# Local attention layers: keys and values without zero blocks, heads on two row tiles, a new order of steps

## The chip, the cores and the metric

The kernel runs on all 8 NeuronCores of one Trainium2 chip, each core on its own: half of one of four sequences. The metric is device time in microseconds (us) of the slowest core. The engines of a core are named as in the profile: PE (TensorE; PEld its weight loads), DVE (VectorE), ACT (ScalarE), POOL (GpSimd) and SP (which here only issues DMAs).

## The reference, cut to what matters

The first part is a delta-rule attention layer, untouched by the change. The second is six layers of windowed attention, each with a gated feed-forward layer. Every one of them does this (16 heads of 64 channels, windows of 32 tokens, f32 throughout):

```python
def attn_layer(x, Wqkv, qs, ksc, Wo):
    q, k, v = jnp.split(x @ Wqkv, 3, -1)           # then split into 16 heads
    q = l2norm(q) * qs
    k = l2norm(k) * ksc
    q = q * cos * scale + rotate_half(q) * sin * scale
    k = k * cos * inv + rotate_half(k) * sin * inv
    # local attention: a window of 32 queries sees its own 32 keys and the 32 before them
    sim = jnp.einsum('bhwie,bhwje->bhwij', bq, bk2) * QK_SCALE
    attn = softmax(where(mask, -max, sim))
    out = jnp.einsum('bhwij,bhwje->bhwie', attn, bv2)
    return out.transpose(0, 2, 1, 3).reshape(b, n, INNER) @ Wo

def ffn_layer(x, g, bln, W1, b1, W2, b2):
    xn = layernorm(x) * g + bln
    a, gate = jnp.split(xn @ W1 + b1, 2, -1)
    return a * gelu(gate) @ W2 + b2

for i in range(6):
    x = attn_layer(shift_tokens(x), ...) + x
    x = ffn_layer(shift_tokens(x), ...) + x
```

## The kernel before, in words

`local_layers` computes these six layers. A core has 5 tiles of 128 tokens (`MT`), so there are 30 tiles (`TILES`), each worked on in two half steps of 8 heads (`s`, 60 in all, `NIT`). All engines run the same software pipeline: a loop over `g`, in which each step function is called for half step `g` plus a fixed distance (`half(scores, g)`, `half(values, g - 2)`), or once per tile (`whole(...)`). The order of the calls inside the loop, one list for each engine, is written out by hand; engines execute in order and meet only at semaphores.

One half step on PE: three projections (`project`, L1619: keys, queries and values, each 128x512, into PSUM banks p[0] and p[1] in turn); four turns, that is transposes of 4 blocks of 128x128 through the one bank `turn_bank` (rotated keys and queries, L1637; the exponents of the scores, L1668, "probs"; the attention output, L1689, "att"); `scores` and `values`; and `output`, 4 of a tile's 8 products with Wo (L1700), into p[3]. Once per tile there are `centre`, `variance`, `gates`, `linear` and `down` of the feed-forward layer, all in p[5].

`scores` (L1646) first writes the mask with one bf16 product of 512 columns (L1652), then adds 16 products (L1659): 4 pairs of heads by 4 windows. The two heads of a pair lie one above the other in the partitions. The stationary operand is a window of queries of both heads (128 rows x 32 columns), the moving one the keys of both, 128 columns: in `kx` the first head's keys stand in partitions 0 to 63 with zeros below, the second's in 64 to 127 with zeros above. So 4 windows occupy the 4 column groups of the array at the same time, half of the rows meet zeros, and all scores land in p[4]. `values` (L1680) has the same form with `v2` and 130 columns. An f32 product of this kind is two MATMUL records and two LDWEIGHTS records. The blocks of zeros are set once, by POOL, before the local layers.

The turned keys leave `turn_bank` in two parts: ACT copies partitions 0 to 63 (`take_keys`, L1797), DVE 64 to 127 (`take_keys`, L1957, with a semaphore of its own, `high_taken`). ACT also takes queries (L1805), probs (L1812), att (L1819) and values (L1777), squares the projections (L1764), and computes exponents, inverse norms and GELU, this last between two loads of a function table (L1841, L1849). DVE rotates keys and queries (L1927), sums the squares (L1944), and does the maximum and the subtraction of the softmax (L1963, L1967), the division (L1972, L1976), the residual (L1982) and the elementwise part of the feed-forward layer. POOL adds the two rotated parts (L1874), scales by the inverse norm (L1883), and makes the next layer's rotary tables (L1905). SP copies each half step's values from `v_tok` to `v2` by DMA, 10 copies per half step, and loads the weights of a later layer.

## Time and profile before

| what | value |
|---|---|
| median of 3 runs (lowest, highest) | 901.93 us (900.4, 901.97) |
| the profiled execution | 907.35 us |
| its span, slowest core (core 0) | 905.6 us |
| the other seven cores | 885.2 to 899.1 us |
| busy, share of the span | PE 91%, PEld 65%, DVE 73%, ACT 62%, POOL 44% |
| local layers, of the span | about 317 us to 897 us |

The page gives a profile of core 0. Busy time counts an engine as occupied from the start of an instruction to its (for PE: modelled) end, so a PE that is busy all the time can still run its instructions closer together or further apart; for PE the distance between two starts is what to read. The granted clock is a share of 2.4 GHz: 1.00 is 2.4 GHz, 0.50 is 1.2 GHz. In the local layers one tile follows another in the same pattern, so the period of one tile is the number to look for.

### The profile page before, as it was taken

What the parts mean: (1) busy time and instruction counts of PE and PEld (TensorE: products, weight loads), DVE (VectorE), ACT (ScalarE), POOL (GpSimd) and SP (SyncE); (2) the same over time, 40 slices, a digit from 0 to 9 for tenths busy, and PEclk for the clock granted to TensorE, in tenths of its full rate; (3) what the DMA queues carried; (4) which work ended last, traced back from release to release, by engine and by line L of the source; (5) the groups of instructions that cost most, each with busy time, mean ns of one, the idle gap of its engine ahead of it and who ended that gap; (6) DMA issues with size and microseconds to landing.
All of it is one profiled execution on the core that took longest, in us unless ns stands there. A gap on an engine that the chain in (4) does not pass through costs nothing. (4 is left out here: it accounts for less than half of the span.)

```text
span 905.6 us, 23700 instructions; the slowest of 8 cores (885.2 to 905.6 us)
## 1 busy us (share of the span) xinstructions
PE 820.4 (91%) x8999; PEld 591.8 (65%) x8999; DVE 660.2 (73%) x1301; ACT 558.7 (62%) x1169; POOL 402.2 (44%) x438
## 2 busy tenths in 40 slices
PE   4795699898699779999999999999999999999984
PEld 2495585585587435776777677777766777776763
DVE  1837635828762468888888888888887888888743
ACT  2545524348342346777777777777776777777763
POOL 2641505346413166555554655465544645454400
PEclk9868577759759999999999999999999999999996
DMA  3002100001102152252225222532252222222210
GB/s 94 1 1 53 21 2 0 1 1 36 38 2 94 63 165 49 67 177 64 59 63 172 68 61 62 166 72 67 58 170 65 56 65 57 66 52 63 63 42 14
DMA packets 57168, 56.37 MB, mean 62 GB/s; under 512 B 22880, under 2 KB 55392, under 8 KB 56288
## 3 DMA queue, kind: packets, MB, share of 16 engines
q1 hardware_dynamic: 57056, 54.86, 22.7%
q8 instruction: 72, 1.18, 0.6%
q14 instruction: 40, 0.33, 0.1%
HBM read 21.10 MB, written 1.90 MB: 25 GB/s over the span
## 5 line engine op out<-in xcount | busy, mean ns | idle before, releaser
L1874 POOL TENSOR_TENSOR turn<-prod 128x512 f32<-128x512 f32 x120 | 152.8, 1274 | 250.2 <-DVE prod L1927 250.0
L1927 DVE TENSOR_TENSOR prod<-banks,tt_tabs 128x1024 f32<-128x1024 f32 x120 | 146.2, 1220 | 31.0 <-PE banks L1619 28.1
L1883 POOL TENSOR_TENSOR turn<-turn,rs 128x512 f32<-128x512 f32 x120 | 122.8, 1046 | 6.1 <-ACT rs L1788 6.1
L1619 PE MATMUL banks<-w2s,y 128*128 128x512 f32 x240 | 124.2, 599 | 0.0
L1637 PEld LDWEIGHTS banks<-msk,turn 128*128 128x128 f32 x480 | 56.5, 142 | 46.1 <-issue 39.9
L1944 DVE TENSOR_REDUCE ss<-sq 128x8 f32<-128x512 f32 x120 | 81.6, 683 | 2.8
L1637 PE MATMUL banks<-msk,turn 128*128 128x128 f32 x480 | 74.9, 279 | 6.0 <-POOL turn L1883 4.2
L1680 PEld LDWEIGHTS banks<-pre_v,pt 128*32 128x32 f32 x1920 | 49.9, 108 | 43.1 <-ACT ot L1819 22.0
L1764 ACT ACTIVATE sq<-banks 128x512 f32<-128x512 f32 x120 | 69.6, 580 | 6.5 <-DVE prod L1927 6.5
L1805 ACT ACTIVATE qt<-banks 128x512 f32<-128x512 f32 x60 | 35.9, 598 | 54.8 <-PE banks L1637 54.8
L1680 PE MATMUL banks<-pre_v,pt 128*32 128x130 f32 x1920 | 66.3, 277 | 0.0
L1619 PE MATMUL banks<-act_room,y 128*128 128x512 f32 x120 | 62.9, 610 | 2.3 <-DVE y L2009 1.7
L1659 PE MATMUL banks<-at_kx,qt 128*32 128x128 f32 x1920 | 64.9, 276 | 0.0
L1659 PEld LDWEIGHTS banks<-at_kx,qt 128*32 128x32 f32 x1920 | 48.8, 109 | 19.8 <-issue 19.8
L1322 DVE SCALAR_TENSOR_TENSOR pre_v<-banks,cw,pre_v 128x509 f32<-128x509 f32 (+1 forms) x84 | 49.1, 652 | 7.3 <-ACT pre_v L913 7.0
L1797 ACT ACTIVATE at_kx<-banks 64x512 f32<-64x512 f32 x60 | 35.1, 586 | 28.9 <-PE banks L1637 28.9
L1957 DVE COPY at_kx<-banks 64x512 f32<-64x512 f32 x60 | 41.7, 694 | 13.0 <-PE banks L1637 12.0
L1963 DVE TENSOR_REDUCE mx<-banks 128x8 f32<-128x512 f32 x60 | 41.2, 687 | 8.8 <-PE banks L1659 6.1
L627 PE MATMUL banks<-xn,w1s 128*128 128x512 f32 (+2 forms) x56 | 39.1, 816 | 9.0 <-DVE pre_v L1322 9.0
L1812 ACT ACTIVATE pt<-banks 128x512 f32<-128x512 f32 x60 | 35.9, 598 | 15.0 <-PE banks L1668 14.9
L1700 PE MATMUL banks<-ot,w2s 128*128 128x128 f32 x320 | 42.6, 276 | 1.5 <-ACT ot L1819 1.5
L1976 DVE TENSOR_TENSOR att<-banks,rc 128x512 f32<-128x512 f32 x60 | 41.5, 692 | 2.1
(237 smaller groups left out, 1768.6 us busy)
## 6 DMA issues: line engine op xcount, KB each, us to landing
pre_v<-v_tok SPq DMA_DIRECT2D x360, 65.0 KB, 2.1
w2s<-in_weights SPq DMA_DIRECT2D x4, 2713.5 KB, 11.7
pre_v<-v_tok SPq DMA_DIRECT2D x236, 32.5 KB, 1.9
act_room<-in_weights SPq DMA_DIRECT2D x1, 2713.5 KB, 13.6
act_room<-in_weights SPq DMA_DIRECT2D x1, 2048.0 KB, 8.6
w1s<-in_w SPq DMA_DIRECT2D x1, 966.0 KB, 7.3
lower<-pre_v SPq DMA_DIRECT2D x12, 64.0 KB, 1.8
sub_a<-lower SPq DMA_DIRECT2D x4, 192.0 KB, 3.0
```

Source lines behind the costliest of these rows:

```text
L1322: ins = v.scalar_tensor_tensor(dst, p[n % 4][0:m, first:tap + C - (KS - 1)], cw[0:m, n, tap:tap + 1], dst, ALU.mult, ALU.add)
L1619: pe.matmul(a_bank(n), shifted(y, t), w[t // MT % WSLOTS][:, at:at + 512], start=True, stop=True).then_inc(proj_done, 1)
L1637: last = pe.transpose(turn_bank[:, i * P:(i + 1) * P], src[:, i * P:(i + 1) * P], ident)
L1659: last = pe.matmul(sc[n * WIN:(n + 1) * WIN, i * P:(i + 1) * P], qt[:, j, n * WIN:(n + 1) * WIN], keys, start=False, stop=True, skip_group ...
L1680: last = pe.matmul(pv[n * WIN:(n + 1) * WIN, i // 2, i % 2 * 2:i % 2 * 2 + 2, :], pt[:, s % 2, i, n * WIN:(n + 1) * WIN], v2[:, h, n, :, i ...
L1700: last = pe.matmul(out_bank, w[t // MT % WSLOTS][:, at:at + P], ot[:, s % 3, i, :], start=(h == 0 and i == 0), stop=(h == 1 and i == UP - 1))
L1764: a.activation(sq[:, r % 2, :, :].rearrange("p h d -> p (h d)"), a_bank(3 * s + kind), ACT.Square)\
L1874: gp.tensor_tensor(turn[:, r % ROTS, :, :].rearrange(halves, s=2), prod[:, r % 2, 0, :, :].rearrange(halves, s=2), prod[:, r % 2, 1, :, :] ...
L1883: gp.tensor_tensor(turn[:, r % ROTS, :, :], turn[:, r % ROTS, :, :], along(rs[:, s % 2, kind, :], DH), ALU.mult).then_inc(rot_done, 1)
L1927: v.tensor_tensor(prod[:, r % 2, :, :, :], a_bank(n).rearrange("p (h d) -> p h d", h=HU).unsqueeze(1) .to_broadcast([P, 2, HU, DH]), tabs[ ...
L1944: v.tensor_reduce(ss[:, s % 2, kind, :], sq[:, r % 2, :, :], AX.X, ALU.add).then_inc(red_done, 1)
L1957: v.tensor_copy(kx[HI, s % 2 * UP:(s % 2 + 1) * UP, 1, at:at + NW, :], turn_bank[HI, :].rearrange("p (i n k) -> p i n k", i=UP, n=NW))\
```

## The change

The keys and values lie without zeros: `kx` and `v2` lose their dimension `x`, and each head of a pair has its own products, of 64 rows x 32 columns with 64 (65) moving columns. A burst thus has 32 products, not 16. The upper head (rows `LO`) writes one PSUM bank, the lower (`HI`) another: scores go to banks 3 and 4, as values went to 6 and 7. The mask is written by two products of 256 columns, one per bank. ACT takes all turned keys in one copy; DVE's copy and `high_taken` are gone. `output` runs once per tile with its 8 products, and its result joins the rotation of banks p[0] and p[1] (`FLATS`, `flat_free`), which has 7 users per tile in place of 6; `ot` has 4 slots. All four lists of steps have a new order. In PE's, `values` follows `scores` directly. At the end of the diff stand the four loops over `g`: PE, ACT, POOL, DVE (of ACT and DVE the lines after the change).

```diff
+KEYS, QUERIES, VALUES, OUT = range(4)
-TURNS = ((A_TURN, -3), (K_TURN, 0), (Q_TURN, 0), (P_TURN, -1))
+TURNS = ((Q_TURN, 0), (P_TURN, -1), (A_TURN, -2), (K_TURN, 1))
+FLATS = ((OUT, -4), (VALUES, 1), (KEYS, 2), (QUERIES, 2))
...
-    turn_bank, out_bank, sc, ffn_bank = p[2], p[3][:, 0:P], p[4], p[5]
-    sc_in = sc.rearrange("p (e n) -> p e n", e=HU)
+    turn_bank, sc, ffn_bank = p[2], banks[:, 3:5, 0:UP * 2 * WIN].rearrange("p x (i n) -> p x i n", i=UP), p[5]
...
+                def flat_free(kind, s):
+                    n = flat_at[kind, s]
+                    if n >= 2:
+                        before, at = flats[n - 2]
+                        if before == VALUES:
+                            pe.wait_ge(v_taken, at + 1)
+                        elif before == OUT:
+                            pe.wait_ge(res_done, at + 2)
+                        else:
+                            pe.wait_ge(sq_done, 2 * at + before + 1)
...
-                    pe.matmul(sc_in, idb[:], kmask[:, min(t % MT, 1):min(t % MT, 1) + 1, :]
-                              .to_broadcast([P, HU, 2 * WIN]), start=True, stop=False, skip_group_check=True)
+                    for x in range(2):
+                        pe.matmul(sc[:, x, :, :], idb[:], kmask[:, min(t % MT, 1):min(t % MT, 1) + 1, :]
+                                  .to_broadcast([P, UP, 2 * WIN]), start=True, stop=False, skip_group_check=True)
                     for i in range(UP):
                         j = h * UP + i
-                        for n in range(NW):
...
+                        for x, r in enumerate((LO, HI)):
+                            for n in range(NW):
+                                at = t % 2 * NW + n
+                                keys = kx[r, j, at - 1:at + 1, :] if at else kx[r, j, RING - 1::1 - RING, :]
+                                last = pe.matmul(sc[n * WIN:(n + 1) * WIN, x, i, :],
+                                                 qt[r, j, n * WIN:(n + 1) * WIN], keys,
+                                                 start=False, stop=True, skip_group_check=True)
...
+                        for x, r in enumerate((LO, HI)):
+                            for n in range(NW):
+                                last = pe.matmul(pv[n * WIN:(n + 1) * WIN, x, i, :],
+                                                 pt[r, s % 2, i, n * WIN:(n + 1) * WIN], v2[r, h, n, i, :],
+                                                 start=True, stop=True, skip_group_check=True)
...
                 for g in range(FIRST, LAST):
-                    whole(gates, g - 6)
-                    half(turn_att, g - 3)
+                    whole(output, g - 4)
+                    half(project_values, g + 1)
+                    whole(linear, g - 6)
+                    half(turn_queries, g)
+                    whole(variance, g - 5)
+                    half(project_keys, g + 2)
+                    whole(down, g - 6)
+                    half(turn_probs, g - 1)
                     half(project_queries, g + 2)
                     for _ in range(OCCUPIED_FIRST.get(g, 0)):
                         keep_busy(pe, p[3], msk)
-                    half(values, g - 2)
-                    whole(linear, g - 6)
-                    half(turn_keys, g)
-                    half(output, g - 3)
-                    whole(down, g - 6)
-                    half(project_values, g + 2)
-                    half(turn_queries, g)
-                    half(project_keys, g + 3)
+                    half(turn_att, g - 2)
+                    half(scores, g)
+                    half(values, g - 1)
+                    half(turn_keys, g + 1)
                     whole(centre, g - 4)
-                    half(turn_probs, g - 1)
-                    half(scores, g)
-                    whole(variance, g - 4)
+                    whole(gates, g - 5)
...
                 for g in range(FIRST, LAST):
+                    half(square_keys, g + 2)
+                    half(square_queries, g + 2)
+                    half(take_keys, g + 1)
+                    whole(norm_squares, g - 4)
+                    whole(gelu, g - 5)
+                    half(exponents, g)
+                    half(take_queries, g + 1)
                     half(take_values, g + 2)
...
                     whole(inverse_deviation, g - 4)
+                    half(take_probs, g)
                     half(inverse_norms, g + 2)
...
+                    half(take_att, g - 1)
...
                 for g in range(FIRST, LAST):
-                    half(swapped_queries, g + 2)
-                    half(scale_keys, g + 1)
-                    half(scale_queries, g + 1)
+                    half(scale_keys, g + 2)
+                    half(scale_queries, g + 2)
                     half(swapped_keys, g + 3)
+                    half(swapped_queries, g + 3)
                     half(next_table, g + 3)
...
                 for g in range(FIRST, LAST):
+                    whole(gated, g - 6)
+                    half(rotate_keys, g + 2)
+                    whole(layer_out, g - 6)
+                    half(rotate_queries, g + 2)
+                    whole(normed, g - 5)
+                    half(shifted_scores, g)
+                    half(normalise, g - 1)
                     half(sum_keys, g + 2)
+                    whole(residual, g - 3)
                     half(sum_queries, g + 2)
```

## Rows read from the trace of the kernel before

**Rows 1.** Windows: stretch, us, busy (x) PE, PEld, DVE, ACT, POOL, clock, DMA, GB/s.
```profile
601.34:619.59 18.25, 18.25 (x214) 12.98 (x213) 15.95 (x28) 13.89 (x28) 10.32 (x11) 1.00 0.25 60
...
340.00:880.00 540.00, 532.09 (x6235) 378.51 (x6235) 458.71 (x779) 401.57 (x808) 273.42 (x251) 1.00 0.30 80
```

**Rows 2.** All waits of PE, 420 to 800 us: total, times, longest.
```profile
PE banks L1700 <- issue: 2.2, 1, 2.2
```

**Rows 3.** Timeline of PE in one tile: start, us to end, instruction.
```profile
601.34 0.60 PE L1637 MATMUL banks<-msk,turn 128*128 128x128 f32 x4
601.78 1.02 PE L1619 MATMUL banks<-act_room,y 128*128 128x512 f32 x2
602.64 0.38 PE L1708 MATMUL banks<-y,msk 128*128 128x128 f32 x2
...
603.29 0.38 PE L1652 MATMUL banks<-kmask,idb 128*128 128x512 bf16 x1
603.60 1.08 PE L1659 MATMUL banks<-at_kx,qt 128*32 128x128 f32 x32
604.62 0.49 PE L1712 MATMUL banks<-xsq,msk 128*128 128x128 f32 x2
...
605.38 1.02 PE L1619 MATMUL banks<-act_room,y 128*128 128x512 f32 x2
606.33 1.10 PE L1680 MATMUL banks<-pre_v,pt 128*32 128x130 f32 x32
607.36 0.66 PE L1637 MATMUL banks<-msk,turn 128*128 128x128 f32 x4
```

**Rows 4.** Windows on L1659 alone: PE, then PEld instructions begun by then; clock.
```profile
603.59:603.63 0.04, 0.03 (x4) 0.03 (x4) 1.00 0.34 104
603.59:603.70 0.11, 0.10 (x4) 0.10 (x8) 1.00 0.68 170
603.59:603.76 0.17, 0.16 (x8) 0.16 (x12) 1.00 0.91 214
```

**Rows 5.** Timeline of PE, two bursts of 32-row products in the delta layer.
```profile
93.91 1.48 PE L702 MATMUL banks<-at_kx 32*32 32x16 f32 x96 [7.61 <-DVE at_kx L1412]
95.18 1.48 PE L739 MATMUL banks<-at_kx,pre_v 32*32 32x16 f32 x93
97.81 0.23 PE L739 MATMUL banks<-at_kx,pre_v 32*32 32x16 f32 x2 [1.15 <-issue]
```

**Rows 6.** Windows on L702 alone, deep in its burst; columns as in rows 4.
```profile
94.80:94.85 0.05, 0.05 (x18) 0.05 (x14) 0.50 0.00 0
94.80:94.88 0.08, 0.08 (x22) 0.08 (x18) 0.50 0.00 0
```

**Rows 7.** Lines L745 and L750, 262 to 266 us: ns min/median/max, first and last start.
```profile
L745 PE MATMUL banks<-pre_v,at_kx x24: 236/236/257, 263.4 to 264.8; 32*32 32x32 f32 x24
...
L750 PE MATMUL banks<-at_kx,pre_v x48: 236/236/257, 263.7 to 265.1; 32*32 32x32 f32 x48
```

**Rows 8.** Groups of instructions by form: busy us, mean ns | idle before.
```profile
L601 PEld LDWEIGHTS banks<-msk,at_kx 128*128 128x128 f32 x96 | 21.3, 332 | 0.9 <-issue 0.8
...
L1957 DVE COPY at_kx<-banks 64x512 f32<-64x512 f32 x41 | 28.5, 694 | 7.8 <-PE banks L1637 7.2
...
L1797 ACT ACTIVATE at_kx<-banks 64x512 f32<-64x512 f32 x41 | 24.0, 585 | 14.8 <-PE banks L1637 14.8
L1805 ACT ACTIVATE qt<-banks 128x512 f32<-128x512 f32 x41 | 24.5, 598 | 40.1 <-PE banks L1637 40.1
```

**Rows 9.** Timeline of ACT, the GELU of one tile.
```profile
612.27 1.28 ACT L1841 ACT_TABLE_LOAD   x1
613.74 0.88 ACT L1847 ACTIVATE hid<-banks,w2s 128x128 f32<-128x128 f32 x3 [0.19 <-PE banks L1717]
614.63 1.28 ACT L1849 ACT_TABLE_LOAD   x1
```

**Rows 10.** Timeline, the start of the local layers.
```profile
329.01 0.64 POOL L1905 TENSOR_TENSOR tt_tabs<-act_room,w2s 128x256 f32<-128x256 f32 x1 [3.70 <-DMA w2s<-in_weights]
331.93 0.66 PE L1637 MATMUL banks<-msk,turn 128*128 128x128 f32 x4 [4.16 <-POOL turn L1883]
```

**Rows 11.** Timeline, output of the last tile's second half step.
```profile
884.34 1.16 PE L1700 MATMUL banks<-ot,w2s 128*128 128x128 f32 x8 [0.98 <-ACT ot L1819]
```

More of the change, by code:

```diff
@@ L1554, in whole, with flat_bank @@
                 step(t)
-        def a_bank(n):
-            return p[n % 2]
+        flats = [(kind, g + ahead) for g in range(FIRST, LAST) for kind, ahead in FLATS
+                 if 0 <= g + ahead < NIT and (kind != OUT or (g + ahead) % 2 == 0)]
+        flat_at = {flat: n for n, flat in enumerate(flats)}
+        def flat_bank(kind, s):
+            return p[flat_at[kind, s] % 2]
         with nc.Block(no_gpsimd_drain=True) as block:
@@ L1610, in project @@
                         weights_of(t // MT)
-                    if n >= 2:
-                        before, what = divmod(n - 2, 3)
-                        if what < 2:
-                            pe.wait_ge(sq_done, 2 * before + what + 1)
-                        else:
-                            pe.wait_ge(v_taken, before + 1)
+                    flat_free(kind, s)
                     at = (W_K, W_Q, W_V)[kind] + h * 512
-                    pe.matmul(a_bank(n), shifted(y, t), w[t // MT % WSLOTS][:, at:at + 512],
+                    pe.matmul(flat_bank(kind, s), shifted(y, t), w[t // MT % WSLOTS][:, at:at + 512],
                               start=True, stop=True).then_inc(proj_done, 1)
@@ L1678, in values @@
                     for i in range(UP):
-                        for n in range(NW):
-                            last = pe.matmul(pv[n * WIN:(n + 1) * WIN, i // 2, i % 2 * 2:i % 2 * 2 + 2, :],
-                                             pt[:, s % 2, i, n * WIN:(n + 1) * WIN], v2[:, h, n, :, i, :],
-                                             start=True, stop=True, skip_group_check=True)
+                        for x, r in enumerate((LO, HI)):
[3 more added lines that the diff above has]
+                                                 start=True, stop=True, skip_group_check=True)
                     last.then_inc(pv_done, 1)
@@ L1691, in turn_att, with output @@
                     last.then_inc(t_done, 1)
-                def output(s):
-                    t, h = s // 2, s % 2
-                    pe.wait_ge(t_taken, turn_at[A_TURN, s] + 1)
-                    if h == 0 and t:
-                        pe.wait_ge(res_done, 2 * t)
-                    for i in range(UP):
-                        at = W_O + (h * UP + i) * P
-                        last = pe.matmul(out_bank, w[t // MT % WSLOTS][:, at:at + P], ot[:, s % 3, i, :],
-                                         start=(h == 0 and i == 0), stop=(h == 1 and i == UP - 1))
+                def output(t):
+                    pe.wait_ge(t_taken, turn_at[A_TURN, 2 * t + 1] + 1)
+                    flat_free(OUT, 2 * t)
+                    for j in range(NP2):
+                        at = W_O + j * P
+                        last = pe.matmul(flat_bank(OUT, 2 * t)[:, 0:P], w[t // MT % WSLOTS][:, at:at + P],
+                                         ot[:, (2 * t + j // UP) % OTS, j % UP, :],
+                                         start=(j == 0), stop=(j == NP2 - 1))
                     last.then_inc(o_done, 1)
@@ L1763, in square @@
                         a.wait_ge(red_done, r - 1)
[L1764 removed]
+                    a.activation(sq[:, r % 2, :, :].rearrange("p h d -> p (h d)"), flat_bank(kind, s), ACT.Square)\
                         .then_inc(sq_done, 1)
@@ L1796, in take_keys @@
                     pairs = slice(s % 2 * UP, (s % 2 + 1) * UP)
-                    a.activation(kx[LO, pairs, 0, at:at + NW, :],
-                                 turn_bank[LO, :].rearrange("p (i n k) -> p i n k", i=UP, n=NW), ACT.Copy)\
+                    a.activation(kx[:, pairs, at:at + NW, :],
+                                 turn_bank.rearrange("p (i n k) -> p i n k", i=UP, n=NW), ACT.Copy)\
                         .then_inc(t_taken, 1)
@@ L1975, in normalise @@
                         v.wait_ge(t_done, turn_at[A_TURN, s - 2] + 1)
-                    v.tensor_tensor(att[:, s % 2, :, :].rearrange("p (k e) n -> p k e n", k=2), pv[:, :, :, 0:DH],
+                    v.tensor_tensor(att[:, s % 2, :, :].rearrange(heads_apart, x=2), pv[:, :, :, 0:DH],
                                     rc[:].unsqueeze(3).to_broadcast([P, 2, UP, DH]), ALU.mult).then_inc(att_done, 1)
                 def residual(t):
-                    v.wait_ge(o_done, 2 * t + 2)
+                    v.wait_ge(o_done, t + 1)
                     for rows in (LO, HI):
-                        v.tensor_tensor(own(y1, t, rows), out_bank[rows, :], own(y, t, rows), ALU.add)\
+                        v.tensor_tensor(own(y1, t, rows), flat_bank(OUT, 2 * t)[rows, 0:P], own(y, t, rows), ALU.add)\
                             .then_inc(res_done, 1)
```

80 lines of the change are left out of this document (24 added, 56 removed).

## The prediction

> **What bounds the kernel now.** I read the windows first. One tile of the local layers takes 18.25 us, and in it PE is busy 18.25 us, DVE 15.95, ACT 13.89, POOL 10.32, at a granted clock of 1.00, which is 2.4 GHz [rows 1]. The stretch from 340 to 880 us holds 540 / 18.25 = 29.6 such tiles. PE's waits come next: in 380 us of these layers PE had one idle stretch, 2.2 us [rows 2]. So PE sets the period. Busy time alone can hide slack, so I then read the distances between starts in PE's timeline [rows 3]: a turn takes 0.44 us (601.34 to 601.78), a projection 0.86 (601.78 to 602.64). Back to back, a tile needs 6 projections (5.16 us), 8 turns (3.5), 16 records of output (a turn's four records take 0.44, so about 0.11 each: 1.75), 22 such records of the feed-forward layer (2.4), and, twice, the bursts of scores and values with the mask. The latter, per half step [rows 3]: mask 0.31 (603.29 to 603.60), scores 1.02 (603.60 to 604.62), entry into values 0.09 (605.38 + 0.86 to 606.33), values 1.03 (606.33 to 607.36), together 2.45. The sum is 5.16 + 3.5 + 1.75 + 2.4 + 4.90 = 17.7; at most 0.5 us of 18.25 is waiting or start-up. A gain must come from PE's own work, and the bursts, 4.90 us of a tile, are what the change touches.
>
> **Scores and values.** Before, a burst is 32 MATMUL records. After, it is 64, each with half the columns, on 8 places of the array (2 row groups by 4 column groups). What does a record cost? Bound by the array: today 4 records stream together, 0.107 us each (256 columns' worth of cycles for 128 f32 columns), or 26.7 ns apart; 8 places with 0.053 us each give 6.7 ns apart. Bound by issue: the fine windows show 4 MATMULs begun by 603.63, none more until 603.70, 4 more by 603.76, while 8 weight loads had begun by 603.70 [rows 4]. So today's pairs start in clusters: four within about 0.03 us, then a pause until their place is free. Issue does not set today's 26 ns. Deep in a burst of 96 pairs it looks the same: 4 begin between 94.85 and 94.88 [rows 6], although the average there is (1.48 - 0.21) / 95 = 13.4 ns [rows 5], at half clock. Lastly, L745 and L750 share a row group and lie in different column groups; 72 records of 53 ns (64 cycles at 1.2 GHz) in 1.7 us [rows 7] are 24 ns apart, so neighbours on the same rows do run side by side. No row shows two row groups below each other in one column group at the same time. The ends are therefore 6.7 ns (all 8 run together, issue as in the clusters) and 26 ns (each pair keeps today's distance). I take 6.7 to 7: the clusters are the same instructions at the same clock, the other rows only averages with another limit.
>
> At 6.7 ns, per half step: mask 0.31 (the same 512 columns, in two), scores 64 x 0.0067 = 0.43, values 0.43 directly behind, the last record's 0.05, and 0.10 for the change of tiling at the end (the entry is in the mask's 0.31). That is 1.32 against 2.45, so 1.13 less, 2.26 per tile. Of this about 0.2 per half step is the change of tiling and the tail that the adjacency of scores and values saves.
>
> The Trainium skill (TensorE: Matmul & The Clock Gate, Part 1) says that start-to-start never drops below about 25 ns however small the product is. By it 128 pairs would take 3.2 us and the change would lose; rows 5 contradict it at 13.4 ns, for tiles of several places, so I don't sum by it. TensorEngine Tiling (Array Packing) of the same skill, Gotcha 1, says that different row tiles write different PSUM banks and cannot access one bank simultaneously; the change gives them banks of their own, and by this page 6.7 ns is open. No row here shows it.
>
> **The rest of PE.** Output: same 16 records per tile. Turns and projections: same. So PE's period is 18.25 - 2.26 = 15.99, with today's waits kept.
>
> **DVE** loses 2 copies of 0.694 per tile [rows 8]: 15.95 - 1.39 = 14.56 busy. Today that copy is hidden behind PE and its removal alone is worth 0 to the 0.5 us of waiting; with PE at 16 it is needed, as 15.95 busy with gaps between 28 instructions would not fit. **ACT** takes 128 partitions in place of 64: 598 against 585 ns [rows 8], +0.03 per tile, 13.9 busy, hidden. POOL and SP: same count of instructions and DMAs (10 copies of values per half step, now asked for one step earlier, since values run one step earlier; same bytes). POOL's 10.3 fits.
>
> **The new order** I laid out by hand with PE's distances. The even step begins with output (0 to 1.75), then turn of queries at 3.4, keys' projection 3.8, turn of probs 5.3, queries' projection 5.8, turn of att 6.6, scores 7.4, values 7.8, turn of keys 8.5; the odd step follows at 9.1 and ends with gates at 15.8. Three places are tight. (a) ACT's GELU with its two table loads takes 612.27 to 615.91, 3.6 us [rows 9]. It starts after the odd step's keys are taken, about 15.9, and its values are there at 18.1; linear wants them at 15.8 + 2.6 = 18.4. (b) In the odd step ACT must take queries, values, two small steps of the layer norm and probs between the turn of queries and the turn of att, 2.4 us on PE; it needs about 2.5. (c) POOL's scaled keys are ready about 0.2 before their turn. Residual needs the last step's output (2.0 after its start) and must free the bank by 3.8: DVE does it by 2.8. Wrong by a little, each costs a tenth or two. I add 0.2: 16.2 us per tile. Bounds: 15.8 (today's waits vanish) to 16.9 (two of these late by 0.4).
>
> **Ends of the stage.** Today POOL waits 3.70 us for the second layer's weights before it can scale the first keys, and PE 4.16 [rows 10]; the new order scales before it makes that table. Between 0 and -4, since later work meets the same wait; I take -2. The last tile's output now does all 8 products at the end: 8 records more, 884.34 to 885.34 minus latency, +0.9 [rows 11]. POOL clears half as much before the stage, which is behind other work: 0. Instruction supply: a dense burst once ran dry for 1.15 us after some 190 pairs [rows 5], and rows 2 show one of 2.2 us. PE gets 120 x 32 = 3840 more pairs; bounds 0 to +6, I take +2.
>
> **Sum.** 29.6 x (18.25 - 16.2) = -60.7; -2 + 0.9 + 2 = +0.9; total -60. The profiled execution, 907.35, would be 847; the median of the runs, 901.93, lies 5.4 below it, and with the same shift of -60 it is 842.
>
> **Rivals.**
> *A half supply.* The pairs come 10 ns apart (between the cluster and the 13.4 of rows 5): 128 x 10 = 1.28, with mask and tail 1.74, saves 0.71 per half step, 1.42 per tile: 29.6 x 1.22 (0.2 for tight places) = -36: 866. For it: only averages of 13.4 are shown over a long burst. Against: there the array, at half clock, explains the 13.4.
> *Row groups don't overlap.* Records of one column group go one after the other: 13.3 ns, 1.71 + 0.46 = 2.17, saves 0.28 (adjacency only), 0.56 per tile: 29.6 x 0.56 = -17: 885. Nothing in the trace excludes it.
> *Slower: a pair keeps its distance.* If the load of a place can't run while its column group streams, or each pair keeps today's 26 ns for another reason, 128 pairs take 3.33, with mask and tail 3.79 against 2.45: +2.7 per tile, +79: 981. With loads of 27 ns (L601: 128 columns 21.3 / 96 = 0.22 us at half clock [rows 8], so 32 columns 27 ns at full) in series with 53 ns of streaming in each column group it is 20 ns, 3.02: +0.57 per half step, +34: 936. The point from which it decides is (2.45 - 0.46) / 128 = 15.5 ns a pair. Against it stand rows 4, where loads run while the same rows stream, and rows 7. The skill's floor (same page and section as above) is a case of this; I give it 0.04 of the 0.12 below, since rows 5 speak against it, and its time here is that of 26 ns, 981.
> *The change does not do what it says.* PE's bursts stay equal because all is bound elsewhere: excluded by rows 1 and 2 except through the waits; within 0.2% then.
>
> **Chances.** Forecast (6.7 to 8 ns, 825 to 863) 0.60; half supply 0.11; no overlap 0.14; slower 0.12; no change 0.03. The range reaches from 828 over the first two and most of the third, to 886. Faster by over 0.2% 0.85, within 0.2% (1.8 us, what a measurement of this kernel can tell from none) 0.03, slower 0.12.
>
> **What would show it.** Scores and values with 3840 MATMUL records each, `64*32`; from the first scores to the turn of keys about 1.0 us (1.8 without overlap, 2.7 at 20 ns); clusters of eight starts. Tile period 16.2; DVE busy 14.6 of it, ACT 13.9; no L1957. Waits of PE for ACT in front of the turn of att and for POOL in front of the turn of keys, tenths each. It is wrong if the pair distance is over 10 ns, if PE waits over 0.5 us per tile, or if the clock falls in the local layers: PE is at 1.00 there [rows 1] and stays 97% busy, so I expect no change of it.

## The result, and the profile after

| | kernel before | changed kernel |
|---|---|---|
| median of the runs | 901.95 us | 936.46 us (928.87 to 938.62, 4 runs) |
| ratio, 95% interval | 1 | 1.0409 [1.0381, 1.0438] |
| profiled execution: span | 905.6 us | 935.7 us |
| local layers, first projection to the final sum's first turn | 317.31 to 899.30 | 319.03 to 929.38 |

The change makes the kernel 4.1% slower; the prediction had said 842 us, faster. Times here are medians over all executions of a run; ratios, and the time of a run that names one execution, leave out those in which the cores of one die ran longer at a lower granted clock. The first rows of the page of the changed kernel:

```profile
span 935.7 us, 31381 instructions; the slowest of 8 cores (907.3 to 935.7 us)
PE 798.6 (85%) x12899; PEld 596.7 (64%) x12899; DVE 613.1 (66%) x1241; ACT 557.1 (60%) x1169; POOL 395.6 (42%) x438
q8 instruction: 103, 1.69, 0.8%
```

Windows of the changed kernel, columns as in [rows 1]:

```profile
614.26:631.10 16.84, 16.84 (x345) 12.70 (x343) 14.32 (x25) 13.82 (x30) 9.86 (x10) 1.00 0.25 60
340.00:880.00 540.00, 488.07 (x9481) 362.41 (x9480) 397.98 (x685) 380.14 (x771) 265.12 (x248) 0.97 0.30 79
577.00:580.00 3.00, 1.15 (x112) 1.00 (x95) 1.67 (x3) 1.12 (x3) 3.00 (x4) 1.00 0.03 5
580.00:583.00 3.00, 1.86 (x8) 1.67 (x8) 1.52 (x4) 0.51 (x2) 0.83 (x1) 0.65 0.04 11
583.00:586.00 3.00, 3.00 (x12) 1.37 (x12) 0.56 (x1) 1.79 (x6) 0.00 (x0) 0.78 0.32 76
```

A tile in which nothing goes wrong takes 16.84 us, 1.41 us less than the 18.25 of [rows 1]. But over the whole stretch PE is busy 488.07 us of 540, where before it was 532.09 [rows 1]: it idles 52 us. Its waits in the changed kernel, 322 to 930 us and then 420 to 800 us (the stretch of [rows 2]); columns: total, times, longest:

```profile
PE banks L1694 <- issue: 50.7, 25, 4.7
PE banks L1649 <- issue: 1.0, 1, 1.0
PE banks L1631 <- issue: 1.0, 2, 0.5
PE banks L1712 <- issue: 0.6, 1, 0.6
...
PE banks L1694 <- issue: 32.9, 16, 4.7
```

"Issue" is time in which PE waited for nothing that the profile shows (below I call it a stall), and L1694 is the values' product. The timeline of PE, an undisturbed burst, one with a stall, and the stall behind which the clock fell:

```profile
619.59 0.38 PE L1664 MATMUL banks<-kmask,idb 128*128 128x256 bf16 x2
619.91 0.86 PE L1672 MATMUL banks<-at_kx,qt 64*32 64x64 f32 x64
620.57 0.85 PE L1694 MATMUL banks<-pre_v,pt 64*32 64x65 f32 x64
621.35 0.66 PE L1649 MATMUL banks<-msk,turn 128*128 128x128 f32 x4
...
421.85 0.70 PE L1694 MATMUL banks<-pre_v,pt 64*32 64x65 f32 x47
424.29 0.35 PE L1694 MATMUL banks<-pre_v,pt 64*32 64x65 f32 x17 [1.74 <-issue]
...
577.32 0.83 PE L1694 MATMUL banks<-pre_v,pt 64*32 64x65 f32 x63
581.14 0.26 PE L1694 MATMUL banks<-pre_v,pt 64*32 64x65 f32 x1 [2.99 <-issue]
```

Scores take 0.66 us (619.91 to 620.57) and values 0.78: 10.3 and 12.2 ns a pair of load and product, against 32 ns before for twice the work (1.02 / 32, [rows 3]). Both lie below the 13.3 ns that the prediction gave for row groups that follow one another. So row tiles do run together. But the burst of 128 pairs often stops in its second half for 1.4 to 2 us, at the longest 4.7. Where PE idled for 2.99 us, the granted clock, 1.00 until 580 us, is 0.65 and 0.78 in the next two windows: part of that time PE runs at the lower level, 1.2 GHz. It also fell behind some shorter stalls, as behind the one of 1.89 us that ended at 559.22:

```profile
560.50:563.50 3.00, 3.00 (x10) 1.86 (x10) 1.45 (x3) 1.46 (x4) 0.00 (x0) 0.50 0.25 60
```

**The account of the stage.** The stage is 28.4 us longer (610.35 against 581.99). From stage start to the first output that closes a tile it is 8.9 us shorter (354.80 - 319.03 against 362.00 - 317.31). From the last such output to the end it is 2.65 us longer (17.61 against 14.96). The 29 tile periods between take 34.6 us more (556.97 against 522.34). In these, an undisturbed tile's 1.41 us would have given 41 back, so 75 us are lost: some 50 are the stalls (53.3 by the waits above, less 2.6 ahead of the first output). At a mean clock of 0.97 over 540 us, some 16 us of full-speed time are missing behind them, if PE's work is taken to scale with the clock. The last 9 us are not broken down.

**Where a stall falls.** I counted MATMUL records from each stall to the next: 124 or 125, or 376, or 500, always close to 1, 3 or 4 times 125, and at the same records of the program on all eight cores. The page's row on the instructions' own DMA shows the block: 1.69 MB in 103 packets are 16.4 KB each, and PE's 7800 instructions more than before (12899 products against 8999, and as many loads) brought 31 packets more (72 before), one per 252. A spacing of 125 records is 250 instructions with the weight loads; the waits between them, which the profile does not count, would fill up the packet. The Trainium skill (Runtime: NRT & Kernel Launch, Instruction fetch mechanics) says the same of size, 16 KiB blocks of 256 instructions, and adds that crossing a block boundary is mostly hidden because dispatch is slower than the fill. In this trace the size agrees and the hiding does not hold in these bursts.

**The packets themselves.** The trace has a time for each packet of this queue, q8. The DMA view of the changed kernel, 421 to 423 us and then 578 to 580 (the row has 40 slices of 0.05 us and marks where a packet sets out; 4.2% of 16 engines for 2 us are 1.34 us of one; the 4 in the first row is a packet of another queue):

```profile
DMA  0000000009000000000400000000000000000000
q8 instruction: 1, 0.02, 4.2%
...
DMA  0000000009000000000000000000000000000000
q8 instruction: 1, 0.02, 4.0%
```

The first packet is under way from 421.49 to 422.84. PE ran dry at 422.55 and goes on at 424.29, 1.45 us after the landing. The same holds throughout: in the local layers of all the traces shown here, on all cores, 1201 stalls of over 0.6 us ended 1.1 to 1.7 us behind the landing of such a packet. The stall of 2.2 us of the kernel before [rows 2] is one of them, and its stall of 1.15 us in the delta layer [rows 5] ended 1.35 us behind one. In the changed kernel's local layers a packet takes 0.88 to 1.52 us. It mostly sets out 24 to 113 MATMUL records ahead of the first record that it brings, with a median near 70. In the four longest stalls it set out late, 0.31 to 2.22 us after PE had run dry.

### The profile page after: what moved, and what is told of

It is laid out like the page before. It is cut to its first block and busy times, and to the rows that moved or that the text cites. A ratio compares the mean times of both kernels' runs of the same rounds, so it can differ in the third digit from the quotient of the medians.

```text
span 935.7 us, 31381 instructions; the slowest of 8 cores (907.3 to 935.7 us)
## 1 busy us (share of the span) xinstructions
PE 798.6 (85%) x12899; PEld 596.7 (64%) x12899; DVE 613.1 (66%) x1241; ACT 557.1 (60%) x1169; POOL 395.6 (42%) x438
## 3 DMA queue, kind: packets, MB, share of 16 engines
q8 instruction: 103, 1.69, 0.8%
## 5 line engine op out<-in xcount | busy, mean ns | idle before, releaser
L1694 PE MATMUL banks<-pre_v,pt 64*32 64x65 f32 x3840 | 60.8, 229 | 50.9 <-issue 50.7
L1810 ACT ACTIVATE at_kx<-banks 128x512 f32<-128x512 f32 x60 | 35.8, 597 | 105.5 <-PE banks L1649 105.5
L1649 PE MATMUL banks<-msk,turn 128*128 128x128 f32 x480 | 81.1, 294 | 2.3 <-ACT at_kx L1810 1.1
L1694 PEld LDWEIGHTS banks<-pre_v,pt 64*32 64x32 f32 x3840 | 47.7, 106 | 52.4 <-issue 51.9
L1777 ACT ACTIVATE sq<-banks 128x512 f32<-128x512 f32 x120 | 65.3, 598 | 5.4 <-DVE prod L1940 5.4
L1703 PEld LDWEIGHTS banks<-msk,att 128*128 128x128 f32 x240 | 25.2, 140 | 44.2 <-issue 44.2
L1672 PE MATMUL banks<-at_kx,qt 64*32 64x64 f32 x3840 | 51.8, 224 | 0.0
L1672 PEld LDWEIGHTS banks<-at_kx,qt 64*32 64x32 f32 x3840 | 42.1, 105 | 12.6 <-issue 12.6
L1832 ACT ACTIVATE ot<-banks 128x512 f32<-128x512 f32 x60 | 35.9, 598 | 17.3 <-PE banks L1703 17.3
L1987 DVE TENSOR_TENSOR y<-banks,y 64x128 f32<-64x128 f32 x60 | 17.4, 290 | 41.8 <-PE banks L1712 40.8
## 6 DMA issues: line engine op xcount, KB each, us to landing
w2s<-in_weights SPq DMA_DIRECT2D x4, 2713.5 KB, 10.8
act_room<-in_weights SPq DMA_DIRECT2D x1, 2713.5 KB, 11.2
```

The source lines that it names most:

```text
L1649: last = pe.transpose(turn_bank[:, i * P:(i + 1) * P], src[:, i * P:(i + 1) * P], ident)
L1672: last = pe.matmul(sc[n * WIN:(n + 1) * WIN, x, i, :], qt[r, j, n * WIN:(n + 1) * WIN], keys, start=False, stop=True, skip_group_check=True)
L1694: last = pe.matmul(pv[n * WIN:(n + 1) * WIN, x, i, :], pt[r, s % 2, i, n * WIN:(n + 1) * WIN], v2[r, h, n, i, :], start=True, stop=True, s ...
L1777: a.activation(sq[:, r % 2, :, :].rearrange("p h d -> p (h d)"), flat_bank(kind, s), ACT.Square)\
```

## The experiments

The theory S (supply): PE's instructions arrive in blocks of 256, and a dense run of pairs uses them faster than they come, so PE stalls where a block ends deep in a run. Rivals: D, the stalls come from the data (the values' transfers, banks, VectorE); O, the new order of steps is slow in itself.

**Shifting the program by 30 records.** Fifteen one-column products of two records each, put ahead of the local layers:

```
+ for _ in range(15): one-column product into a bank not yet used
```

> The changed kernel with 15 products of one column (30 MATMUL and 30 LDWEIGHTS records) added once at the start of the local layers. Theory S (supply): PE's instructions arrive in blocks of 256 (two stalls of the changed kernel are always 124-125, 376 or 500 MATMUL records apart, that is 1, 3 or 4 blocks), and PE runs dry when a block ends inside the values' burst. Then every stall moves 30 records earlier in the kernel's own program: where 23 records of the burst were left there are 53, those that had over 34 left go out of the burst, others come in; number (25 in values' bursts) and time equal within 15% and 1%. Rival D (data): values' burst waits for something of its own, the DMA of v2, a PSUM bank or an engine. Then the stalls stay at the same records.

939.59 us in one execution. Every end of a block at which PE stalls moved by just these 30 records, and the values have 26 stalls (46.6 us) where they had 25 (50.7). The one at 424.29 above, with 47 pairs in front of it and 17 behind, is now:

```profile
422.47 0.96 PE L1694 MATMUL banks<-pre_v,pt 64*32 64x65 f32 x47 [1.92 <-issue]
```

with 17 in front and 47 behind. So a stall hangs on a place in the instruction stream, not on data: D falls.

**Something between scores and values.** The turn of keys (four full-array products, 0.6 us) put between the two:

```
  half(scores, g)
+ half(turn_keys, g + 1)
  half(values, g - 1)
- half(turn_keys, g + 1)
```

> The changed kernel with the turn of the next keys put between scores and values (PE's list alone). Theory S: the sequencer gets 0.44 us more for the same instructions, so stalls shrink by 0.3 to 0.4 us each (25 of them), but the change of tiling is paid twice more, 0.2 us per half step: 925 to 940 us. If only the length of an unbroken dense burst counts (128 pairs, half a block's worth over), the stalls nearly vanish: 885 to 895. Rival D: as many and as long stalls, 945 to 950 for the added changes of tiling.

933.12 us, ratio 1.0283 [1.0232, 1.0333], inside S's 925 to 940. The stalls in the values stay; 420 to 800 us, against 32.9 in 16 above:

```profile
PE banks L1694 <- issue: 26.8, 17, 3.1
```

All eight cores have 26 to 28 stalls of over 0.6 us from the start of the local layers on, against 24 to 28 in the changed kernel. So 64 pairs are not safe by their number: one turn of 0.6 us in front of them does not give the supply its time back. The median of the 25 in the values is 1.18 us, against some 1.7: the other work takes nearly its own 0.6 us off a stall, but does not remove it.

**Values in the old form.** 32 products on 128 rows with zero blocks, the scores as changed:

```
- for x, r in enumerate((LO, HI)):
-     for n in range(NW): pe.matmul(pv[.., x, i, :], pt[r, ..], v2[r, h, n, i, :])
+ for n in range(NW): pe.matmul(pv[.., i // 2, ..], pt[:, ..], v2[:, h, n, :, i, :])
```

> The changed kernel, with values' products alone in the form of before: 16 of 128 rows with v2's zero blocks and 130 columns. Scores stay split. Theory S: values' burst takes 0.2 us more per half step (+13 us), but asks for 32 pairs in 0.85 us, so it cannot run dry: no stalls of PE by issue (-56 us) and no loss of the clock behind them: tile period 17.2, 875 to 890 us. Rival D: stalls stay, 945 to 955.

898.16 us, ratio 0.9966 [0.9935, 0.9997], above my 875 to 890. An undisturbed tile takes 17.53 us, where I had expected 17.2, and the stalls do not vanish as I had expected of 32 pairs: they are fewer and shorter (10.5 us in 9 from 420 to 800 us, of 0.65 to 1.05 but for one of 3.3).

**The order alone.** Both forms as before, with zero blocks, in the new order; the copy of the upper keys, which that form needs, stands behind the key sums in VectorE's list:

```
+ half(sum_keys, g + 2); half(take_keys, g + 1)
```

> The new order of steps, the output in the projections' banks and the take-over once per tile, but keys and values both with zero blocks, as before, and DVE's copy of the keys. Theory S: no stalls by issue; PE needs per tile what it did before less two changes of tiling (0.4 us): period 17.9 to 18.2, 890 to 902 us. Rival O (the order is what costs): 915 us or more, PE waiting for ACT, DVE or POOL by name.

927.0 us, ratio 1.030 [1.027, 1.033], no stall on issue. This is the number that rival O gave, 915 or more with a wait by name: PE waits 1.22 us a tile for that copy. To see whether the wait comes from the copy's place alone, I moved the copy ahead of the key sums.

> The new order of steps alone, scores and values both in the old form with the zero blocks, and the copy of the keys standing ahead of the copy of the key sums in VectorE's list. Theory (the order of steps by itself costs PE nothing but the wait of 1.22 us a tile that the copy's place brought in): the wait shrinks to 0.5 us or less, the period of a tile to 17.9 to 18.5 us, no stall on instructions, the time 895 to 910. Rival (the new order itself loses time on another wait): the period stays near 19.1 and the time at 920 to 927.

907.1 us, ratio 1.0077 [1.0041, 1.0113]. From 420 to 800 us PE's only wait of weight is that for the copy, halved:

```profile
PE banks L1652 <- DVE at_kx L1971: 12.6, 20, 0.6
```

The period is 18.52 us, 17.9 without the wait. So O holds only with the copy behind the key sums: otherwise the order costs little by itself and has no stalls with 32-product bursts. This run also gives today's price of both old forms at full clock, side by side (scores 0.89, values 1.01):

```profile
608.50 1.08 PE L1674 MATMUL banks<-at_kx,qt 128*32 128x128 f32 x32
609.39 1.08 PE L1695 MATMUL banks<-pre_v,pt 128*32 128x130 f32 x32
610.40 0.66 PE L1652 MATMUL banks<-msk,turn 128*128 128x128 f32 x4
```

**The bursts apart.** The changed kernel with the values moved behind the projection of values, so that the longest run is 64 pairs:

```
  half(project_values, g + 1)
+ half(values, g - 2)
  ...
  half(scores, g)
- half(values, g - 1)
  (VectorE: normalise(g - 2) first in its list, in place of normalise(g - 1))
```

> The changed kernel with one thing moved: the values of a half step follow the projections of TensorE's list, and no longer stand right behind the scores of the next half, so that the 128 pairs of product and weight load are two bursts of 64 with dense 512-column products between them. Theory (a dense run of short instructions outpaces the supply of instructions, and only the end of a run of more than about 75 pairs runs dry): the supply recovers between the bursts, stalls on a block's end are few or none, the period of a tile is 16.8 to 17.0 us throughout, the granted clock stays at 1.00, and the time is 936 less some 56 us of stalls and of slow clock behind them: 864 to 880. Rival (every block of 256 instructions that ends anywhere in such a burst stalls, however long the burst): as many stalls as before or more, the time 915 or above. Rival 2 (the values' products themselves are what runs dry, for their weights' sake): the stalls go with the values to their new place, 925 to 945.

885.28 us, ratio 0.9822 [0.9774, 0.987]: faster than the changed kernel, and than the one before, though by 2% or not is open. In 340 to 880 us three stalls are left, all of them beside weight loads: 1.76 at 401.78, 2.36 at 577.02 (in scores), and 2.02 at 489.08. Both rivals fall, but the time missed my 864 to 880, since the period is 17.5 to 17.6 us and not 16.9. PE's timeline shows why:

```profile
676.77 1.02 PE L1631 MATMUL banks<-w2s,y 128*128 128x512 f32 x2
677.73 0.86 PE L1694 MATMUL banks<-pre_v,pt 64*32 64x65 f32 x64
678.52 0.93 PE L1730 MATMUL banks<-xn,act_room 128*128 128x128 f32 x6
679.28 0.60 PE L1649 MATMUL banks<-msk,turn 128*128 128x128 f32 x4
...
690.54 0.86 PE L1672 MATMUL banks<-at_kx,qt 64*32 64x64 f32 x64
691.33 0.66 PE L1649 MATMUL banks<-msk,turn 128*128 128x128 f32 x4
```

A pair of projections takes 0.96 before row-tiled values (676.77 to 677.73), 0.86 before a full-array product. Scores take 0.79 when a full-array product follows (0.90 in the other half step), 0.66 when values follow. The products right behind the values take 0.76 where they took 0.66 elsewhere, and a turn right behind a burst 0.49 where it took 0.44. So the way into row tiles costs about 0.1, and the way out 0.2 to 0.3: 0.13 or 0.24 in the burst's last distance and 0.05 to 0.1 in the product behind. The order apart has two more of each in a tile: +0.20 at the entries, +0.37 in the scores, +0.15 behind the bursts, together 0.7 us.

**Fewer bytes beside the blocks.** The changed kernel with the weights of layers 3 to 5 loaded for 8 columns only (these layers compute with what is in the buffers):

```
- sp.dma_start(w[load % WSLOTS][:, :], weights[load])
+ cols = slice(0, WCOLS if load < WSLOTS else 8)
+ sp.dma_start(w[load % WSLOTS][:, cols], weights[load][:, cols])
```

> The changed kernel, with the weights of layers 3 to 5 loaded for 8 columns only, so that these layers compute with weights left in the buffers (the output is not the reference's); every instruction is as before, only the bytes of these transfers are gone. Theory (a block of instructions comes by the same DMA engines as the weights, and waits behind them): the longest stalls in the values, 4.7 us near 500, 2.1 near 591 and 3.7 near 698, shrink to 1.6 to 1.9 us, the stalls that stand beside no weight load stay, and the time is 8 to 12 us under the changed kernel's: 924 to 928. Rival (the long stalls have another cause, the transfers of x or of the output among them): they stay and the time is 933 to 939.

927.58 us, as expected. Behind 420 us no stall is over 2.04 us any more, where the changed kernel has five from 2.1 to 4.7; the number of stalls stays. From 420 to 800 us (the values' product is L1695 here):

```profile
PE banks L1695 <- issue: 26.9, 16, 2.0
```

So a block that comes while 2713.5 KB of weights are on their way waits for them, as at 500.67 (4.71 us) and 698.37 (3.71). The packets say so too: the weights were asked for at 485.91 and 685.90, and the packets set out at 498.17 and 695.82, 2.2 and 1.2 us after PE had run dry. One does not fit by its place: the 2.99 us at 581.14 have DMA at 0.03 beside them (the window above), and here 1.62 are left of them. Its packet too set out late, at 578.47, 0.31 us after PE had run dry, but what held it is open.

**Values first.** The scores split, the values in the old form, and these ahead of the scores:

```
  half(mask, g)
+ half(values, g - 1)
+ half(scores, g)
```

> The kernel with the scores split in two row tiles and the values in the old form, but with the values of the half before ahead of the scores, so that the 32 slower products stand first and the 64 fast pairs last in the burst. Theory (what runs dry is the instructions issued soon after a dense run of pairs): with dense projections of 512 columns behind the 64 pairs the next block has time to come, stalls are few, the period 17.5 us throughout and the time 878 to 888. Rival (a block's end stalls wherever it falls behind 64 pairs or inside them): as the kernel with the order the other way, 893 to 905.

892.05 us, ratio 0.9886 [0.9836, 0.9936], between my two theories' ranges. Stalls are as many as the other way round (9.7 us in 10 from 420 to 800 us). The first of my reasons, that it is the work behind the burst that gives the supply its time, is not borne out: what stands ahead counts. In a run of 32 slow and 64 fast pairs, blocks that end 51 to 61 pairs into the fast ones stall for 0.8 to 1.4 us; those that end at 45 or less do not.

**Weights in pieces.** The bursts apart, and the weights of layers 2 to 5 in eight transfers of some 340 KB, one a half step:

```
+ over, piece = divmod(s - 8, LU)
+ sp.wait_ge(w_loaded, loaded(over + 2, piece))
+ sp.dma_start(w[..][:, PIECES[piece]], weights[..][:, PIECES[piece]])
```

> The kernel with the bursts apart, with the weights of layers 2 to 5 loaded in eight transfers of some 340 KB, one each half step, and no longer in one of 2713.5 KB. Theory (the three stalls that are left, 1.76, 2.02 and 2.36 us at 401.78, 489.08 and 577.02, come from blocks of instructions that wait behind a weight load): they go, the clock stays at 1.00 behind them, the period is 17.5 to 17.6 us throughout, and the time is 4 to 10 us under that kernel's 885: 875 to 881. Rival (they stay wherever a block ends in a burst while any transfer runs, or the pieces disturb the transfers of the values): 884 to 892.

876.54 us, ratio 0.973 [0.9694, 0.9765]: the fastest, and within my 875 to 881. PE has no stall on issue of over 0.3 us in the steady part, and none of over 0.6 us in the local layers of any core:

```profile
420.00:800.00 380.00, 379.37 (x7377) 272.33 (x7362) 310.26 (x541) 302.57 (x606) 203.88 (x189) 1.00 0.35 88
```

**The bursts apart, values in the old form.**

> The scores split, the values in the old form of 32 products, and the values apart from the scores, behind the projections: runs of 64 pairs and of 32. Theory (only a run of more than some 80 pairs runs dry): no stall but beside a weight load. The values' 32 pairs last 1.01 us where the split form takes 0.79, but no drain of row tiles is paid on their side, so the period is 17.6 to 17.9 us and the time 884 to 895. Rival (the order apart costs nothing and the split form of the values nothing either): as the kernel with both split, 880 to 885.

891.01 us, ratio 0.9895 [0.984, 0.995]. One stall (2.2 us, beside a weight load). The period is 18.0 to 18.1, above my 17.6 to 17.9: the split values are worth about 0.25 us a half step even with their changes of tiling, and the rival falls.

**A run of 128 pairs of values alone.**

```
- for i in range(UP):
+ for i in [*range(UP), *range(UP)]:
```

> The kernel with the bursts apart, with every product of the values issued twice over (the second time with the same result), so that the values are a run of 128 pairs by themselves and the scores stay at 64. Theory (the length of the dense run decides, not what it computes, nor that scores and values stand together): the stalls come back, at blocks that end more than about 80 pairs into the run, 20 to 28 of them of 1.4 to 2.0 us; 60 bursts more at 0.7 us are 42 to 47 us, the stalls and the clock behind them 35 to 55: 960 to 990. Rival (it takes scores and values together, or the waits between them): no stalls but the three, and 925 to 935.

One execution, 955.88 us with a span of 954.1. The stalls are back, without the scores in the run. Waits of PE, 340 to 900 us:

```profile
PE banks L1694 <- issue: 18.1, 21, 2.2
PE banks L1730 <- issue: 3.5, 1, 3.5
PE banks L1631 <- issue: 2.8, 2, 1.7
```

Their number fits (24), their mean of 1.0 us is below my 1.4 to 2.0, and the time is 4 us under my range. So it takes neither the scores nor their neighbourhood to the values; a long run does it. But the place of a block's end alone does not decide: of the 21 ends that fall 79 or more pairs into the run here, 11 stall for over 0.4 us, six for less, and four (at 80, 86, 94 and 96 pairs) not at all.

**The new forms in the old order.** There scores and values stand apart, as in [rows 3]; the output keeps its turn in the projection banks.

```
  (all four lists as before the change; whole(output, g - 4) in place of half(output, g - 3);
   FLATS = ((QUERIES, 2), (OUT, -4), (VALUES, 2), (KEYS, 3)))
```

> The forms of the changed kernel (no zero blocks, two row tiles and banks, the output in the projection banks) in the old order of steps, in which four full-array steps stand between the scores and the values on one side and six on the other. Theory (the forms are good, and what costs is the new order's run of scores and values, 128 pairs long): few stalls on instructions, those beside weight loads, all under 1 us otherwise; TensorE's own work a tile is 17.4 to 17.7 us as with the bursts apart, and the time 880 to 892, below the kernel before. Rival 1 (the forms by themselves bring the stalls, in any order): 20 or more stalls, 915 to 940. Rival 2 (no stalls, but the output's turn in the projection banks makes TensorE wait for VectorE once a tile by 0.5 to 1 us): 893 to 908.

912.04 us, ratio 1.0148 [1.0085, 1.0211]. Issue stalls in 420 to 800 us are 3 (4.1 us in all, the longest 2.6), which rules out rival 1. But the time is above even rival 2's: the period is 18.39 us, with a wait of 0.4 us a tile, for ScalarE and not VectorE,

```profile
624.15 2.02 PE L1712 MATMUL banks<-ot,w2s 128*128 128x128 f32 x16 [0.39 <-ACT sq L1777]
```

and the rest in distances a little longer than elsewhere (the two turns from 623.14 to 624.15 among them). So in this order the forms gain nothing although the stalls are few; what each of the small distances costs, and whether the output's place in those banks is behind them, I did not separate.

> The same in the old order, with the weights of layers 2 to 5 in eight transfers each. Theory: 5 to 9 us under the run with whole transfers, as between the two kernels with the bursts apart: 873 to 885. Rival (the gaps of the old order are too short and the stalls are not of the weights' making): within 3 us of it.

906.78 us, ratio 1.0066 [1.0029, 1.0103]: 5.3 us less, as expected of the pieces, but far from 873 to 885, since the run with whole transfers had missed its own range.

**What the counts say together.** In the changed kernel, the shifted one and the one with small loads (the first and the last have the same program, so their ends fall at the same places) I placed every end of a block by the records between stalls (those between two stalls by equal spacing, so to within one or two pairs):

```
end of a block falls                        ends   with a stall
within the scores' 64 pairs                  91     0
first 15 pairs of the values                 18     6 (three of them 3.7 to 4.7, beside a load)
pairs 15 to 18 of the values                  5     4
pairs 19 to 63 of the values                 65     65 (0.97 to 4.71, median 1.73)
```

The other three of the 18 stand at 339 to 371 us, at the busy start of the stage. Later than that and away from loads, in these three runs a block that ends less than some 79 pairs into a dense run is there in time, and one that ends later is not. It is a step, not a slope: at pair 21 and at pair 61 the stall is about equally long. The packets show why. In the changed kernel's stalls, the four longest apart, the packet sets out 28 to 105 records ahead, 68 in the median, takes about 1.1 us, and PE goes on 1.4 us behind its landing: together 2.5 us, of which 68 pairs in a dense run cover only some 0.8. The rest, 1.7, is the stall. Where full-array products stand among those records they last longer, and most blocks come in time, but not all: of the 16 ends that fall on the first ten records behind the run, 11 stall, for 0.50 to 3.62 us.

## Why the prediction was wrong

**PE sets the period:** held. **Mask, scores, values at 6.7 ns a pair:** the mechanism held (row tiles overlap), the size did not. The first 25 pairs of an undisturbed burst do come 7 to 8 ns apart, the next 13 take 0.20 us, 15 ns apart; windows on the scores' line alone (PE, then PEld instructions begun):

```profile
619.91:620.10 0.19, 0.19 (x25) 0.19 (x33) 1.00 0.00 0
619.91:620.30 0.39, 0.39 (x38) 0.39 (x42) 1.00 0.00 0
```

I read the distance of the array's cluster from four to eight pairs and used it for 128. The mean is 11.3 ns ((0.66 + 0.78) / 128), over the 10 ns at which I had said that I would be wrong. That is the rival "half supply" in the bursts: mask, scores, values 0.31 + 0.66 + 0.78 = 1.75 where that rival had 1.74 and my forecast 1.32. The 13.4 ns of a long burst [rows 5], which I put down to half clock, was the better guide. The floor of 25 ns of the Trainium skill (TensorE: Matmul & The Clock Gate, Part 1) does not hold for these products in separate tiles, at 11.3 ns, as [rows 5] had said at 13.4.

**0.2 us a tile for tight places:** not needed; period 16.84 against the rival's 18.25 - 1.42 = 16.83. DVE 14.32 and ACT 13.82 busy in that tile, predicted 14.56 and 13.9. **Start -2:** 8.9 us with the different phase of the first output, a miss to the good side beyond the bound of -4. **Tail +0.9:** 2.65.

**Instruction supply +2, bounds 0 to +6:** this is the step that failed and turned the sign. It measured 53.3 us of stalls and about 16 us of slower clock. Without it the stage would have been some 40 us shorter than the old one and not 28 longer. Counted from the kernel before that is about 861, from the changed one's 936.46 about 867: inside the range of 828 to 886, but at the slow end of the forecast's 825 to 863, where the half supply had put it. The rows were there: the stall of 1.15 us in a burst after some 190 pairs [rows 5] and the one of 2.2 us [rows 2], 1.35 and 1.55 us behind the landing of a packet. I took their frequency (a handful in 900 us) for the chance of one, and added a microsecond or two. What had to be asked is what decides whether one happens: how many instructions stand in an unbroken run, and how often the end of a block meets it. The old burst in the local layers was 32 pairs at 32 ns with other work on both sides (603.60 and 606.33, [rows 3]). The change made each 64 at 11 ns, and the order put them side by side into a run of 128, which is as long as a block. Nearly three ends of a block fall on a tile (345 records by 125), and 25 of them in 30 tiles stalled in the values.

My rival on the slower side gave 936, which is the measured time by coincidence: its mechanism, 20 ns a pair, is not what happened. The clock too was said to stay at 1.00; it follows from the idle, not from the work, as it stayed at 1.00 in the run with the weights in pieces, where PE has more to do in the same time and no such stalls.

What each part is worth on this kernel: the order alone +0.8% (with its copy's wait), the forms with the order +4.1%, the same forms and nearly the same order with scores and values apart -1.8%, and with the weights in pieces -2.7%. What stays open: why a packet sets out only some 70 records ahead, what held the one at 578.47, where the last 9 us of the account went, and whether an order exists that keeps the 16.84 us of the adjacent bursts without the stalls.

## What to carry to other kernels

When a change trades few long products for many short ones, count the instructions in each unbroken run as well as their sum, and look in the trace for any stall on issue in a burst: it tells that the run is at the edge of what the supply holds. Compare its end with the packets of the instructions' queue: if it lies a fixed time behind a landing, it is the supply. Keep such runs short with long products between (here runs of 64 pairs with a half step's projections and turns between them left three stalls, each beside a weight load; 128 did not go well, nor did 64 and 64 with one turn between), and don't let a bulk transfer run in one piece beside them. Take the distance of a short instruction from the mean of a burst as long as the planned one, not from its first few.

## What the runs showed of the hardware that I had not expected

- A pair of weight load and product on 64 x 32 tiles costs 7 to 8 ns for the first 25 and 10.3 to 12.2 ns over bursts of 64 that stand together.
- A stall for instructions ends 1.1 to 1.7 us behind the landing of a packet of 16 KB of the instructions' queue (1201 stalls of over 0.6 us in the local layers, all traces and cores). The packet takes 0.88 to 1.52 us and sets out only some 70 MATMUL records ahead of its first.
- A block of 256 instructions that ends past the 19th pair of values (83 pairs into the run) stalled PE 65 times of 65, by 1.73 us in the median and 4.7 beside a weight load of 2713.5 KB; in the first 64 pairs 0 of 91. In the run of 128 values it was 11 of 21 that stalled for over 0.4 us.
- The way from full-array to row-tiled products costs about 0.1 us, the way back 0.2 to 0.3.
- An idle time of PE of 3 us was followed by a granted clock of 0.65 and 0.78 in the next 6 us, and one of 1.89 us by 0.50 from 560.5 to 563.5: a stall can be paid twice. Without stalls the clock stayed at 1.00 from 420 to 800 us.
